# Group-norm reciprocal root moved to VectorE, engine programs reordered, and 84 filler matmuls in the first iteration

## The chip, the cores and the metric

The kernel runs on one core of a Trainium2 chip, written for its five engines directly: TensorE (PE: matmuls and transposes), VectorE (DVE), ScalarE (ACT), GpSimd (POOL) and SyncE (SP), which issues the DMAs. Each engine runs a program of its own, in order, and the programs meet at semaphores. The metric is the device time of one execution in microseconds (us).

## The reference

32 sequences of 64 tokens with 256 channels pass through two layers, all in float32.

```python
# layer 0: cross-attention with keys from the context and the tokens
h  = concat([ctx, x]);  q = x @ q_w + q_b;  k, v = h @ kv_w + kv_b     # 16 heads of 16
a  = softmax(where(mask, q @ k.T / 16, -inf)) @ v
a  = rmsnorm(a @ out_w + out_b + x) * postnorm_w
x  = gelu(a @ w1 + b1) @ w2 + b2 + x
# layer 1: a recurrence over the 64 tokens (32 heads of 8), then a gated feed-forward
xa = layernorm(x); sx = shift(xa) - xa
mw, mk, mv, mr, mg = tanh((xa + sx * maa_x) @ maa_w1) @ maa_w2
w  = exp(-exp(time_decay + tanh((xa + sx*(maa_w+mw)) @ decay_w1) @ decay_w2))
r, k, v = (xa + sx*(maa_i + m_i)) @ W_i.T ;  g = silu((xa + sx*(maa_g+mg)) @ Wg.T)
for l in tokens:  a = outer(k_l, v_l); y_l = r_l @ (u * a + s);  s = a + w_l * s
y  = (y - mean8(y)) * rsqrt(var8(y) + 1e-5) * gn_w + gn_b              # group norm by head
x  = x + (y * g) @ Wo.T
xc = layernorm(x); ...
x  = x + sigmoid(xr2 @ fWr.T) * (square(relu(xk2 @ fWk.T)) @ fWv.T)
```

## The kernel before

The sequences are cut into 8 groups of 4 (256 tokens, two tiles of 128 partitions). Each engine's program is a list of stage functions in a function `both(g0, g1, g2)`: one iteration does layer 0 of group g0 (the parts under `if a`), the recurrence of layer 1 of the group before it (`if b`), and the last part of layer 1 of the group before that (`if c`). `ahead` marks the q, k and v projections of the next group, which are made near the end of the iteration. There are ten iterations: `both(0, None, None)`, `both(1, 0, None)`, six full ones, and two that drain. The order of the work on an engine is written out by hand in that engine's `both`; what waits for what follows from the semaphores. The eight PSUM banks are shared in turn by the uses listed in `BANK_USES`; a use may begin when the use before it in the same bank has been read (`room`), and a reader waits for `full`.

What the change and the later steps touch:

- Group norm of the recurrence's output: TensorE's `variance` (L633) gives the variance of each head in bank 6; VectorE's `var_out` (L1234) copies it with eps added into `gv` (128x64); GpSimd's `group_power` (L1004) raises it to the power -0.5 into `g_rstd`; ScalarE's `widen` (L908) repeats each value 8 times into `g_wide` (128x512); TensorE's `turn_rstd` (L644) transposes that near the start of the next iteration, and VectorE's `group_norm` multiplies.
- Layer norm at the end of layer 0: VectorE's `mlp_out(1)` and `ln_var(0)` give the variance, GpSimd's `ln_power(0)` (L1000) the reciprocal root, which stands behind `group_power` in GpSimd's list, VectorE's `ln_norm(0)` (L1162) writes `xh`, and TensorE's `turn_xa` (L544) transposes it, behind the first two `scores` of the next iteration.
- The gate: `gate_proj` (L677) fills bank 7, ScalarE's `gate_tanh` and VectorE's `gate_out` (L1199) empty it, and `y_sum` (L615) fills the same bank afterwards.
- The norm before the MLP: `out_proj` (L505), then VectorE, ScalarE and GpSimd in turn make `nrm`, which `turn_norm` (L511) transposes and `mlp_up` (L515) multiplies with `w1`.
- Attention: `scores` (L461) gives each row's maximum (`row_max`, VectorE), `turn_max` (L475) transposes the maxima, SyncE's `place_max` (L315) writes them as a row of `q_stack`, and `scores_T` (L483) computes the scores again with the maximum taken off. The stacks `q_stack` and `k_stack` are put together by 12 DMAs (`stack_q`, `stack_k`).
- SyncE's list in the first iteration (L338 to L364) holds all weight loads; they stand between `stacks(0)` and `place_max(0)`.
- `qkv_lo`, made by three VectorE instructions at L1337, is what the first projections wait for.

Of the kernel before, what the change touches and what calls it, by code (L numbers as in the profile page):

```python
# [19 lines left out]
NH0, DH = 16, 16  # L20
# [4 lines left out]
P = 128  # L25
# [31 lines left out]
def build(nc, io):  # L57
# [5 lines left out]
    with ExitStack() as ctx:  # L63
# [39 lines left out]
        power = sb("power", [P, TT * NH1])  # L103
# [67 lines left out]
        gv, g_rstd = (sb(n, [P, TT * NH1]) for n in ("gv", "g_rstd"))  # L171
# [73 lines left out]
        sq_done, gpow_done, gwide_done = sem("sq_done"), sem("gpow_done"), sem("gwide_done")  # L245
# [28 lines left out]
        def _(sp):  # L274
# [75 lines left out]
            stacks(0)  # L350
            load_x(0)
            load_h(1)
            for dst, name in L0_LATER:
                sp.dma_start(dst[:], io[name]).then_inc(l0_w, 16)
            for dst, k, m in w1_parts:
                sp.dma_start(dst[:, :, :].rearrange("p h t -> p (h t)"),
                             io["w1"][:, k, m * 2 * T:(m + 1) * 2 * T]).then_inc(w1_in, 16)
            for dst, name in L1_LOADS:
                sp.dma_start(dst[:], io[name]).then_inc(l1_w, 16)  # L359
            place_max(0)  # L360
# [24 lines left out]
        def _(pe):  # L385
# [43 lines left out]
            def split_in(i, g):  # L429
# [3 lines left out]
                pe.wait_ge(hlo_done, g + 1)  # L433
# [250 lines left out]

            def both(g0, g1, g2):
# [16 lines left out]
                if a: turn_max(g0)  # L702
                if b: proj("v", 2, wv, g1); proj("k", 1, wk, g1)
# [9 lines left out]
                if a: scores_T(6, g0); scores_T(7, g0)  # L713
                if ahead: q_proj(g0 + 1)
                if c: ffn_recept(g2)
                if a: attend(1, g0)
                if b: v_rep(3, g1)
                if ahead: k_proj(0, g0 + 1)
                if b: v_rep(4, g1)
                if ahead: k_proj(1, g0 + 1)  # L720
                if b: v_rep(5, g1)
                if a: out_proj(g0)
                if c: ffn_value(g2)
                if b: v_rep(6, g1); gate_proj(g1); v_rep(7, g1)
                if a: turn_norm(g0)
                if b: y_sum(0, g1)
                if a: mlp_up(0, g0); mlp_up(1, g0); mlp_up(2, g0); mlp_up(3, g0)
# [12 lines left out]
            v_proj(1, 0)  # L740
            both(0, None, None)
# [10 lines left out]
        def _(act):  # L752
# [155 lines left out]
            def widen(g):  # L908
                act.wait_ge(gpow_done, g + 1)
                fn(g_wide.rearrange("p t (n s) -> p (t n) s", s=S),  # L910
                   g_rstd[:, :].unsqueeze(2).broadcast_to([P, TT * NH1, S]), ACT.Copy).then_inc(gwide_done, 1)

# [4 lines left out]
            def both(g0, g1, g2):  # L917
# [5 lines left out]
                if ahead: h_high(g0 + 1)  # L923
                if a: max_T(g0)
# [514 lines left out]
```

## Time and profile before

| | |
|---|---|
| median of 3 runs | 819.65 us (810.49 to 819.97) |
| the profiled execution | 814.3 us, of which the span from the first to the last instruction is 812.5 us |
| TensorE busy, matmuls | 624.0 us (77% of the span) |
| VectorE busy | 457.4 us (56%) |
| GpSimd busy | 310.9 us (38%) |
| mean granted TensorE clock | 0.840 of 2.4 GHz |

The durations come from the one profiled execution, which lies 5.35 us under the median. The granted clock takes two levels, full (1.00, 2.4 GHz) and half (0.50, 1.2 GHz); a figure between them is a mean over a stretch that holds both. Busy time of TensorE holds both levels too, so a busy engine may be at half speed.

### The profile page before, as it was taken

Reading aid. Unit: us, or ns where it says so; the run is one execution under the profiler, and the core shown is the slowest. Engines: PE = TensorE matmul, PEld = TensorE weight load, DVE = VectorE, ACT = ScalarE, POOL = GpSimd, SP = SyncE. Lnnn points to the kernel's source line nnn. Section 1 sums busy time; section 2 is a strip of 40 time slices with the busy share of each in tenths; the row PEclk is TensorE's granted clock in tenths of the full one; section 3 lists DMA queues with packets and bytes.
Section 4 is the critical chain, followed back from the end, with each engine's and each line's share of the span. In section 5 each row is a group of like instructions: output and inputs, shape, how many; then the busy total and the mean of one; then the engine's idle time right before and its main releaser. Section 6 shows DMA issues by size and latency. Waiting matters only on the chain.

```text
span 812.5 us, 10768 instructions
## 1 busy us (share of the span) xinstructions
PE 624.0 (77%) x3992; PEld 484.9 (60%) x3992; DVE 457.4 (56%) x759; ACT 258.5 (32%) x512; POOL 310.9 (38%) x190
## 2 busy tenths in 40 slices
PE   3147878797988799879979798879987995667524
PEld 2146856485676667667668567666766674545213
DVE  5125266826783468626874588445873767258412
ACT  3015314322444225322542244412542162223001
POOL 4020024443633453452634354254445243534350
PEclk9658879897999679895999799977998898979556
DMA  3995700920084004900093008500390000000000
GB/s 108 123 339 47 87 1 27 98 34 1 28 79 67 0 24 36 110 1 2 26 94 50 0 27 68 75 0 2 32 112 2 1 2 1 13 1 0 14 0 13
DMA packets 43765, 35.47 MB, mean 44 GB/s; under 512 B 28112, under 2 KB 33936, under 8 KB 43600
## 3 DMA queue, kind: packets, MB, share of 16 engines
q1 hardware_dynamic: 43152, 34.58, 31.0%
q8 instruction: 20, 0.33, 0.2%
q10 hardware_dynamic: 576, 0.42, 0.2%
q14 instruction: 17, 0.14, 0.1%
HBM read 13.71 MB, written 2.11 MB: 19 GB/s over the span
## 4 chain that ended last, share of the span: by engine, by line
PE 51%; DVE 17%; issue 13%; POOL 9%; SPq 4%; ACT 3%; DMA 2%; DVEq 0%; POOLq 0%; ACTq 0%
PE bank L527 7%; POOL g_rstd L1006 7%; PE bank L393 5%; PE bank L412 4%; PE bank L538 4%; PE bank L501 4%; PE bank L488 4%; SPq L359 3%; PE bank L621 2%; PE bank L471 2%; DVE kv L1226 2%; PE bank L440 2%; DVE kv L1222 2%; PE bank L421 2%; PE bank L403 2%
## 5 line engine op out<-in xcount | busy, mean ns | idle before, releaser
L1033 POOL TENSOR_TENSOR kv<-r,kv 128x512 f32<-128x512 f32 x64 | 90.5, 1419 | 73.8 <-DVE kv L1226 73.8
L1006 POOL TENSOR_TENSOR g_rstd<-gv,power 128x64 f32<-128x64 f32 x8 | 84.4, 10553 | 74.3 <-DVE gv L1236 74.3
L1226 DVE TENSOR_TENSOR_SCAN kv<-w_sh,kv 128x512 f32<-128x512 f32 x64 | 95.0, 1484 | 2.2
L1018 POOL TENSOR_TENSOR kv<-kv,xa 128x512 f32<-128x512 f32 x32 | 37.2, 1176 | 119.2 <-DVE kv L1191 118.7
L471 PE MATMUL bank<-k_stack,q_stack 128*128 128x128 f32 x256 | 49.7, 366 | 19.3 <-issue 17.3
L471 PEld LDWEIGHTS bank<-k_stack,q_stack 128*128 128x128 f32 x256 | 47.2, 280 | 24.1 <-issue 22.0
L538 PE MATMUL bank<-w,prob_T 128*128 128x256 f32 x256 | 60.2, 384 | 0.0
L538 PEld LDWEIGHTS bank<-w,prob_T 128*128 128x128 f32 x256 | 47.5, 190 | 14.7 <-issue 9.2
L1086 DVE TENSOR_REDUCE nmax<-bank 128x4 f32<-128x512 f32 x64 | 41.3, 683 | 21.0 <-PE bank L471 18.9
L1222 DVE TENSOR_TENSOR kv<-k,bank 128x504 f32<-128x504 f32 x64 | 42.6, 666 | 11.0 <-PE bank L613 11.0
L421 PE MATMUL bank<-ident,xh 128*128 128x128 f32 x64 | 14.2, 360 | 43.7 <-DVE xh L1164 43.7
L1191 DVE SCALAR_TENSOR_TENSOR kv<-bank,cols,sx 128x256 f32<-128x256 f32 x64 | 27.1, 476 | 31.8 <-PE bank L566 31.8
L488 PE MATMUL bank<-q_stack,k_stack 128*128 128x128 f32 x256 | 35.5, 284 | 10.6 <-DMA q_stack<-nmax_T 10.1
L777 ACT ACTIVATE prob_T<-bank 128x512 f32<-128x512 f32 x64 | 35.0, 596 | 27.1 <-PE bank L488 26.2
L488 PEld LDWEIGHTS bank<-q_stack,k_stack 128*128 128x128 f32 x256 | 33.6, 200 | 16.6 <-DMA q_stack<-nmax_T 10.4
L1164 DVE TENSOR_SCALAR xh<-x,mv,rstd_ln 128x256 f32<-128x256 f32 x32 | 18.5, 618 | 43.2 <-POOL rstd_ln L1002 42.9
L828 ACT ACTIVATE prob_T<-bank,b 128x256 f32<-128x256 f32 x64 | 26.9, 471 | 46.7 <-PE bank L527 46.7
L621 PE MATMUL bank<-kv,head_sum 128*32 128x512 f32 x128 | 22.0, 765 | 23.6 <-DVE gate L1201 19.5
L1232 DVE TENSOR_TENSOR yc<-bank,bonus 128x512 f32<-128x512 f32 x8 | 5.5, 692 | 59.8 <-PE bank L630 59.8
L421 PEld LDWEIGHTS bank<-ident,xh 128*128 128x128 f32 x64 | 9.1, 180 | 49.0 <-issue 25.0
L910 ACT ACTIVATE xc<-g_rstd 128x512 f32<-128x512 f32 x8 | 5.0, 629 | 87.1 <-POOL g_rstd L1006 87.1
L612 PE MATMUL bank<-v_hi,rep 128*128 128x512 f32 x64 | 31.8, 497 | 0.5 <-DVE kv L1222 0.5
(193 smaller groups left out, 1458.0 us busy)
## 6 DMA issues: line engine op xcount, KB each, us to landing
k_stack<-k_hi SPq DMA_DIRECT2D x32, 256.0 KB, 11.0
h_T<-in_h_T SPq DMA_DIRECT2D x8, 512.0 KB, 3.4
q_stack<-n_hi SPq DMA_DIRECT2D x32, 128.0 KB, 5.1
k_stack<-k_lo SPq DMA_DIRECT2D x16, 256.0 KB, 13.4
q_stack<-n_lo SPq DMA_DIRECT2D x16, 128.0 KB, 7.5
x_tok<-in_x SPq DMA_DIRECT2D x8, 256.0 KB, 3.4
out<-o SPq DMA_DIRECT2D x8, 256.0 KB, 2.2
w<-in_w SPq DMA_DIRECT2D x1, 1024.0 KB, 18.6
```

Of the source, the lines that this page charges most:

```text
L393: last = mm(psum(use)[:, m * T:(m + 1) * T], w[:, k, m * P:(m + 1) * P], x[:, k, :], start=k == 0, stop=k == H - 1)
L421: last = nc.tensor.transpose(psum(use)[:, h * T + t * P:h * T + (t + 1) * P], x[:, t, h * P:(h + 1) * P], ident[:, :])
L471: last = mm(psum(f"S{n}")[:, b * KEYS:(b + 1) * KEYS], q_stack[:, n, b, :, :].rearrange("p a l -> p (a l)"), k_stack[:, n, b * KEYS:(b + 1 ...
L488: last = mm(psum(f"ST{n}")[:, b * P:(b + 1) * P], k_stack[:, n, b * KEYS:(b + 1) * KEYS], q_stack[:, n, b, :, :].rearrange("p a l -> p (a ...
L527: last = mm(psum(f"m{n}")[:, j * T:(j + 1) * T], w[:, k, c:c + P], x[:, k, :], start=i == 0 and j == 0, stop=i == len(parts) - 1, skip_gro ...
L538: last = mm(psum(f"mlp{t}")[:, 0:C], hid[:, k, t * P:(t + 1) * P], w2[:, k, :], start=k == 0, stop=k == FC - 1)
L621: last = mm(psum("y")[32 * i:32 * i + 32, :], head_sum[:, part, :], kv[:, 4 * part + i, :, :].rearrange("p a l -> p (a l)"), start=part == ...
L1006: tt(g_rstd[:, :], gv[:, :], power[:, :], ALU.pow).then_inc(gpow_done, 1)
L1033: tt(states, r1[:, :, :, :].rearrange("p h b l -> p (h b) l"), states, mult).then_inc(rs_done, 1)
L1086: freed(nc.vector.tensor_reduce(nmax[:, n, :], psum(f"S{n}")[:, :].rearrange("p (j k) -> p j k", j=GB), AX.X, amax, negate=True), f"S{n}")
L1222: freed(tt(kv[:, t, :, 1:L], k1[:, :, :, 0:L - 1].rearrange("p h b l -> p (h b) l"), psum(f"vr{t}")[:, :].rearrange("p (a l) -> p a l", l= ...
L1226: nc.vector.tensor_tensor_scan(states, w_sh[:, :, :, :].rearrange("p h b l -> p (h b l)"), states, 0.0, mult, add).then_inc(state_done, 1)
```

## The change

1. `group_power` on GpSimd and `widen` on ScalarE go. VectorE gets a `widen` of its own right behind `var_out`: a first guess from the bits of the number, three Newton steps of three instructions each, and the copy to 128x512, each waiting for the one before by a semaphore.
2. TensorE's list: `v_rep(3)`, `attend(1)` earlier, `ffn_recept` later, `gate_proj` behind `turn_norm`, `y_sum(0)` between the halves of `mlp_up`. ScalarE's and VectorE's lists follow (`pick(1)` earlier, `k_low(1)` later). Only the first projection of a group now waits for `hlo_done`.
3. SyncE's first iteration: it waits for the stacks, loads `x_tok`, `out_w` and `w2`, places the maxima, and then loads `w1` and layer 1's weights. ScalarE's `h_high(1)` goes behind `max_T(0)`.
4. The start of VectorE's program: `qkv_low(0)` ahead of the larger memset.
5. `keep_warm(n)`: n matmuls of 128x512 into bank 7, which the first iteration doesn't use: 36 ahead of it, 20 behind `turn_max`, 8 ahead of `out_proj`, 20 behind it.

```diff
@@ SyncE
             stacks(0)
+            sp.wait_ge(k_in, 96)
             load_x(0)
-            load_h(1)
             for dst, name in L0_LATER:
                 sp.dma_start(dst[:], io[name]).then_inc(l0_w, 16)
+            place_max(0)
+            load_h(1)
             for dst, k, m in w1_parts:
...
             for dst, name in L1_LOADS:
                 sp.dma_start(dst[:], io[name]).then_inc(l1_w, 16)
-            place_max(0)
             load_h(2)
@@ TensorE
-                pe.wait_ge(hlo_done, g + 1)
+                if i == 0:
+                    pe.wait_ge(hlo_done, g + 1)
...
+            def keep_warm(n):
+
+                for _ in range(n):
+                    mm(bank[7][:, :], qkv_hi[:, 0, 0, 0:P], qkv_hi[:, 0, :, :].rearrange("p h c -> p (h c)"), start=True, stop=True)
...
                 if a: turn_max(g0)
+                if a and first(g0): keep_warm(20)
...
                 if a: scores_T(6, g0); scores_T(7, g0)
+                if b: v_rep(3, g1)
                 if ahead: q_proj(g0 + 1)
+                if a: attend(1, g0)
+                if b: v_rep(4, g1)
+                if ahead: k_proj(0, g0 + 1)
                 if c: ffn_recept(g2)
-                if a: attend(1, g0)
-                if b: v_rep(3, g1)
-                if ahead: k_proj(0, g0 + 1)
-                if b: v_rep(4, g1)
                 if ahead: k_proj(1, g0 + 1)
                 if b: v_rep(5, g1)
+                if a and first(g0): keep_warm(8)
                 if a: out_proj(g0)
+                if a and first(g0): keep_warm(20)
                 if c: ffn_value(g2)
-                if b: v_rep(6, g1); gate_proj(g1); v_rep(7, g1)
+                if b: v_rep(6, g1); v_rep(7, g1)
                 if a: turn_norm(g0)
+                if b: gate_proj(g1)
+                if a: mlp_up(0, g0); mlp_up(1, g0)
                 if b: y_sum(0, g1)
-                if a: mlp_up(0, g0); mlp_up(1, g0); mlp_up(2, g0); mlp_up(3, g0)
+                if a: mlp_up(2, g0); mlp_up(3, g0)
...
             v_proj(1, 0)
+            keep_warm(36)
             both(0, None, None)
@@ ScalarE
-                if ahead: h_high(g0 + 1)
+                if ahead and not first(g0): h_high(g0 + 1)
                 if a: max_T(g0)
+                if a and first(g0): h_high(g0 + 1)
...
-                if b: widen(g1)
@@ GpSimd
-                    group_power(g1)
                 if a: ln_power(0, g0)
@@ VectorE
+            def widen(g):
...
+                taken(dve, "var", g)
+                ts(g_rstd[:, :].bitcast(i32), gv[:, :].bitcast(i32), -0.5, float(0x5f3759df), mult,
+                   add).then_inc(newton_done, 1)
+                for n in range(3):
+                    k = g * 10 + 3 * n
+                    dve.wait_ge(newton_done, k + 1)
+                    tt(g_t[:, :], g_rstd[:, :], g_rstd[:, :], mult).then_inc(newton_done, 1)
+                    dve.wait_ge(newton_done, k + 2)
+                    stt(g_t[:, :], g_t[:, :], -0.5, gv[:, :], mult, mult).then_inc(newton_done, 1)
+                    dve.wait_ge(newton_done, k + 3)
+                    stt(g_rstd[:, :], g_t[:, :], 1.5, g_rstd[:, :], add, mult).then_inc(newton_done, 1)
+                dve.wait_ge(newton_done, g * 10 + 10)
+                nc.vector.tensor_copy(g_wide.rearrange("p t (n s) -> p (t n) s", s=S),
+                                      g_rstd[:, :].unsqueeze(2).broadcast_to([P, TT * NH1, S])
+                                      ).then_inc(gwide_done, 1)
...
-                if b: var_out(g1)
+                if b: var_out(g1); widen(g1)
                 if a: mlp_out(1, x1[:, par, :, :], g0); ln_var(0, g0)
...
+            nc.vector.memset(power[:, :], -0.5).then_inc(setup, 1)
+            qkv_low(0)
+            nc.vector.memset(k_stack[0:DH, :, :].bitcast(f32), 0.0).then_inc(setup, 1)
...
+            qkv_low(1)
             dve.wait_ge(mask_in, 16)
             dve.wait_ge(mask_done, 1)
             ts(mask[:, 0:L], mask_i[:, :], 0, MASKED, ALU.is_equal, mult).then_inc(setup, 1)
...
+            qkv_low(2)
```

## Rows read from the trace of the kernel before

**Rows 1.** The page, part 1 (busy time of each engine) and part 5 (costliest groups).

```profile
PE 624.0 (77%) x3992; PEld 484.9 (60%) x3992; DVE 457.4 (56%) x759; ACT 258.5 (32%) x512; POOL 310.9 (38%) x190
...
L1006 POOL TENSOR_TENSOR g_rstd<-gv,power 128x64 f32<-128x64 f32 x8 | 84.4, 10553 | 74.3 <-DVE gv L1236 74.3
```

**Rows 2.** Timeline around the end of a middle iteration: start, duration, instruction, idle before it.

```profile
261.45 0.23 DVE L1236 TENSOR_SCALAR gv<-bank 128x64 f32<-128x64 f32 x1
...
265.00 0.42 DVE L1140 TENSOR_TENSOR x<-bank,x 128x256 f32<-128x256 f32 x1 [3.33 <-PE bank L538]
...
266.21 0.17 DVE L1159 TENSOR_SCALAR vare<-mv 128x2 f32<-128x2 f32 x1
...
272.27 0.70 POOL L1002 TENSOR_TENSOR rstd_ln<-vare,power 128x2 f32<-128x2 f32 x1
...
272.34 0.63 ACT L910 ACTIVATE xc<-g_rstd 128x512 f32<-128x512 f32 x1 [10.60 <-POOL g_rstd L1006]
...
273.01 0.74 DVE L1164 TENSOR_SCALAR xh<-x,mv,rstd_ln 128x256 f32<-128x256 f32 x2 [5.88 <-POOL rstd_ln L1002]
...
273.88 1.11 PE L421 MATMUL bank<-ident,xh 128*128 128x128 f32 x4 [5.20 <-DVE xh L1164]
```

**Rows 3.** Stages of the same stretch: busy time of each engine, then granted TensorE clock.

```profile
264.00:268.00 4.00, 4.00 (x33) 3.90 (x31) 1.96 (x7) 0.00 (x0) 4.00 (x1) 1.00 0.00 0
...
268.00:273.90 5.90, 0.70 (x8) 0.57 (x6) 0.89 (x3) 0.63 (x1) 4.97 (x2) 0.71 0.00 0
...
273.90:290.50 16.60, 16.60 (x58) 12.32 (x58) 9.80 (x19) 3.79 (x8) 2.31 (x2) 0.50 0.00 0
```

**Rows 4.** Timeline of TensorE, later in the iteration that follows.

```profile
296.44 1.12 PE L575 MATMUL bank<-thg,maa_w2g 32*128 32x256 f32 x4 [1.02 <-DVE v_lo L1197]
...
330.64 0.47 PE L403 MATMUL bank<-part_hi,wg_hi 128*128 128x256 f32 x2 [1.18 <-DVE xh L1257]
...
335.98 1.93 PE L621 MATMUL bank<-kv,head_sum 128*32 128x512 f32 x8 [2.77 <-DVE gate L1201]
...
345.64 1.07 PE L621 MATMUL bank<-kv,head_sum 128*32 128x512 f32 x8
```

**Rows 5.** Timeline of VectorE and ScalarE beside that.

```profile
320.33 0.68 DVE L1222 TENSOR_TENSOR kv<-k,bank 128x504 f32<-128x504 f32 x1 [1.88 <-PE bank L613]
...
329.81 0.68 DVE L1257 SCALAR_TENSOR_TENSOR xh<-xh,bank 128x512 f32<-128x512 f32 x1
...
330.73 0.91 ACT L796 ACTIVATE prob_T<-prob_T,rms 128x256 f32<-128x256 f32 x2 [1.78 <-POOL rms L993]
```

**Rows 6.** Waits of TensorE in the last two iterations: us in total, times, longest.

```profile
PE bank L421 <- DVE xh L1164: 8.9, 1, 8.9
...
PE bank L649 <- ACT xc L910: 11.6, 1, 11.6
```

**Rows 7.** Timeline of TensorE in the first iteration.

```profile
18.13 0.63 PE L448 MATMUL bank<-h_hi,qkv_hi 128*128 128x512 f32 x2
...
18.60 0.62 PE L448 MATMUL bank<-h_hi,qkv_lo 128*128 128x512 f32 x2
...
40.39 7.06 PE L471 MATMUL bank<-k_stack,q_stack 128*128 128x128 f32 x32 [17.34 <-issue]
...
58.78 3.68 PE L488 MATMUL bank<-q_stack,k_stack 128*128 128x128 f32 x16 [10.13 <-DMA q_stack<-nmax_T]
...
76.02 1.97 PE L412 MATMUL bank<-out_w,att_T 128*128 128x256 f32 x8 [0.51 <-issue]
...
82.08 0.65 PE L421 MATMUL bank<-ident,prob_T 128*128 128x128 f32 x4 [4.10 <-ACT prob_T L796]
```

**Rows 8.** Timeline of SyncE's queue in the first iteration.

```profile
51.47 0.60 SPq L317 DMA_DIRECT2D q_stack<-nmax_T  x1
```

**Rows 9.** Timeline of the start, VectorE beside GpSimd.

```profile
7.01 2.35 POOL L997 TENSOR_TENSOR h_lo<-h_T,h_hi 128x1024 fp32r<-128x1024 f32 x1 [2.77 <-ACT h_hi L898]
...
7.95 1.46 DVE L1329 TENSOR_SCALAR mask<-mask_i 32x64 fp32r<-32x64 int32 x1 [2.33 <-DMA mask_i<-in_mask]
```

## What the change should do to the time

> **What bounds the kernel now.** I read the page first: TensorE has the largest busy time, 624 us, and the costliest single instruction is GpSimd's power, 10.55 us for a 128x64 tile, eight times [rows 1]. Busy time doesn't say whether that power is on the path, so next comes the timeline around it. There the reader sees a queue: the variance is in SBUF at 261.68, the power runs until 272.3, and behind it in GpSimd's list stands the small layer-norm power of 0.70 us, whose input was ready at 266.38 (266.21 plus 0.17). VectorE's `xh` and then TensorE's `turn_xa` wait for that, TensorE for 5.20 us [rows 2]. The third view is the granted clock: full until that wait, and half for the 16.6 us after it, in which TensorE is busy throughout [rows 3]. So the stall is paid twice, once as idle time and once in matmuls of twice the length. Last come the smaller waits of the same iteration: 1.02 us at `mix_gate`, 1.18 at `gate_proj`, 2.77 at `y_sum`, after which 8 matmuls of one kind take 1.93 us against 1.07 later [rows 4]. TensorE and the waits that stop it set the end. Eight power instructions, with their queue, are the largest single item.
>
> **The power goes to VectorE.** An instruction on 128x64 takes VectorE 0.23 us, a link to the next about 0.05 (265.00 to 266.38 holds several that are linked) [rows 2]: ten of them 2.8 us. The copy to 128x512 took ScalarE 0.63 [rows 2]; I take the same. `widen` is then 3.4 us, an estimate. It stands between `var_out`, which ends at 261.68, and `mlp_out(1)`, which starts at 265.00 after VectorE has been idle for 3.33 us [rows 2]: it fits that gap to within 0.1 us. If each link cost as much as a 128x256 instruction, 0.42 [rows 2], `widen` would be 4.8 and stick out by 1.5 us; it can't cost less than nothing in the gap. Behind it the layer norm runs on: variance at 266.4, GpSimd at once, 0.70, `xh` 0.74, ready at about 268.0. TensorE came to `turn_xa` at 268.68 (273.88 less 5.20) [rows 2]. So the 5.20 us go entirely, or 3.7 with the long links, and `turn_rstd` finds `g_wide` ready too. It happens at the start of iterations 2 to 7: six times 5.2, or 31 us.
>
> **The clock after it.** If no stall comes, the clock should stay up. Then the 16.6 us at half speed would be 8.3 for TensorE alone. But VectorE is busy for 9.80 us of them [rows 3], with row maxima, mixes and the layer norm of the older group, on which TensorE depends; the stretch can't become shorter than that, so at most 6.8 us come back and at least none. The end of none is real: waits of about 1 us on VectorE stand in this stretch already [rows 4] and there will be more when TensorE is fast. I take 4, a little over the middle, since the two rows around the stall [rows 3] show the level following the stall. Six times 4 is 24 us.
>
> The Trainium skill (TensorE: Matmul & The Clock Gate, section "HAM oscillation — how this bites in real kernels") says the same of a wait that recurs with every tile: each one throttles the array anew. By it alone the whole 6.8 would return, as the stall was the only long one there, and the time would be that of the second rival below; the row of VectorE's busy time is why I don't go so far.
>
> **The last two iterations.** There TensorE waits 8.9 us for `xh` and 11.6 us for `g_wide` [rows 6]. For the first, what is left is the layer-norm chain of 1.38, 0.70 and 0.74 us with some 0.3 of links [rows 2]: 5.8 go. For the second, 10.55 and 0.63 are replaced by 3.4: 8 go. Together 14; with long links 11.
>
> **The new order in the body.** `y_sum` no longer stands in front of `mlp_up`, so its wait of 2.77 us for `gate_out` [rows 4] is covered by two parts of `mlp_up`. `gate_proj` no longer waits 1.18 us for `value_gated` in place, but it stands behind `turn_norm`, which waits for `nrm`; ScalarE finished that at 331.64, one microsecond after `gate_proj` could start [rows 4, 5]. So TensorE will now wait at `turn_norm`, for 2 to 3 us unless VectorE gets there earlier. It does, by a little: `v_rep(3)` ahead of `q_proj` removes VectorE's idle 1.88 us [rows 5], and `attend(1)` without `ffn_recept` in front lets `att_out(1)` follow. The moves of `pick(1)`, `k_low(1)` and the dropped wait on `hlo_done` serve that; I give them no price. The sum of the two waits, 4.0 us, is the upper bound. The lower one is zero: the wait only changes its place and is followed by half speed again. I take 3, because `mlp_up` no longer has both the gate and `y_sum` in front of it. Iterations 1 to 7: 21 us (0 to 28).
>
> **The first iteration.** `scores` ended at 47.45 (40.39 plus 7.06) [rows 7], `place_max` was issued at 51.47, behind all the weight loads [rows 8], and its data came at 58.78, under their traffic [rows 7]. Now it goes out as soon as the maxima are there, and the weights behind it. That is worth up to about 6 us at `scores_T`. The start: `qkv_low(0)` comes earlier, but the 17.34 us before `scores` are the stack DMAs [rows 7], and those still begin behind the same setup; I give it 0.5. The fillers: two matmuls of 128x512 follow each other after 0.47 us at full clock (18.13 to 18.60) [rows 7], 0.235 each, and by the two levels 0.47 at half. The 36 are 8.5 to 17 us inside the 17.34: they cost nothing, and most likely they end too early to warm `scores`. The first 20 are 4.7 to 9.4 us behind `turn_max`. The maxima then need between the 0.60 of the issue [rows 8] and the 7.3 that they took under traffic; with an empty queue I take 3, so the fillers stick out by 2 to 6 and give part of the gain of `place_max` away; the clock that they bring returns some of it, as the 16 matmuls of `scores_T` took 3.68 us at half speed [rows 7]. The 8 take 1.9 us at a place where TensorE waits only 0.51 us [rows 7]: a loss of 1.4. The last 20 take 4.7 in a wait of 4.10 [rows 7], a loss of 0.6, and they keep `mlp_up` fast, worth about 2.5 (the wait of 2.77 shows such a loss after it [rows 4]). The weights of layer 1, now behind `place_max`, are needed only in iteration 1. Altogether I take 7, between a loss of 3 and a gain of 10.
>
> The Trainium skill (same page, section "What's actually happening") speaks against the 36: the throttled state is the default and only activity lifts it, so what ended long before the next work doesn't count. Before, the idle 17.34 us were followed by 32 matmuls of 0.22 us each at the half level [rows 7], which agrees.
>
> **The sum.** 31 + 24 + 14 + 21 + 7 = 97 us off the profiled execution's 814.3 gives 717. Against the median of 819.65 that is 12.5% less, and against the fastest run of before still over 11%. Two per cent, 16 us, is about what a measurement here can tell from no change.
>
> **Rivals.**
> - *Only the bare waits go.* VectorE takes over as the pace at the start of each iteration, the clock falls there as before, and the new order only moves a wait. 31 + 14 + 7, with 4 from the order: 56, or 758 us. For it: the 9.80 us of VectorE's work in 16.6 [rows 3], plus 3.4 more per iteration. Against it: VectorE is only 56% busy over the span [rows 1].
> - *All of the clock comes back*, and both waits of the body: 31 + 41 + 14 + 28 + 10 = 124, or 690 us. It needs VectorE without a gap.
> - *VectorE is held by GpSimd during `widen`: slower.* A 32x64 instruction took VectorE 1.46 us and ended just as GpSimd's 2.35 us instruction did [rows 9]. If each of the ten links were held like that, `widen` would be 15.2 us, 11.9 over its gap; `xh` would come 11.2 us late where it was 5.2 late: six times 6 lost, and some 10 in the last two iterations. With 7 and 9 gained in the first iteration and the body, 844 us. The iterations lose from a link of 0.86 us on (a `widen` of 9.2: the gap of 3.33, the 0.7 to spare and the 5.2), the whole kernel from about 1.1. Against it: GpSimd has nothing to do between its last `read_state` and the variance, as it was idle for 74.3 us before its eight powers [rows 1].
> - *The change doesn't do what it says:* `xh` waits for something else, or the fillers delay all; nothing of size moves, some 810 us. The rows show one queue and one releaser, so this is small.
>
> The Trainium skill (GPSIMD Engine Reference, section "Specifications") says that GpSimd shares its SBUF interfaces with VectorE and that instructions with two SBUF inputs contend, as nine of the ten steps are. By that rule the held links could happen; the time would be the 844 us of the third rival.
>
> **How the numbers follow.** Chances: the forecast, 690 to 745, 0.70; bare waits 0.17; all of the clock 0.06; held VectorE 0.03; nothing of size 0.04. The range runs from 686 (all the upper bounds but for a few us) to 768 (the bare waits with long links: 758 plus six times 1.5). Faster by over 2%: the first three, 0.93; within 2%: 0.04; slower: 0.03.
>
> **What would show it.** Right: the group of the power gone from GpSimd and its busy time near 226 us (310.9 less 84.4); VectorE near 484; ten instructions of about 0.25 us after each `var_out`; no wait of TensorE on `xh`; full clock in the first 10 us of an iteration; a wait at `turn_norm` of 2 to 3 us and none at `y_sum`. Wrong: links of 0.4 us and more; a new wait of TensorE on `nmax` or `kv` in the first 15 us with the clock at half; iterations over 83 us where they were about 90; `scores_T` of the first iteration not before 57 us.

## The result and the profile after

The changed kernel takes 726.17 us (median of 4, 718.67 to 728.21) beside 818.96 for the kernel before: a ratio of 0.8871 [0.8784, 0.8957] (in brackets, here and below, the 95% interval), where 717 us was forecast. Measured a second time it took 720.38 (6 runs, 718.54 to 725.52) beside 811.53, 0.8924 [0.8862, 0.8986].

The profiled execution took 728.21 us. First its page: busy times, the granted clock in 40 slices, and the one power that is left on GpSimd (before: [rows 1]).

```profile
PE 607.2 (84%) x4076; PEld 476.6 (66%) x4076; DVE 481.0 (66%) x847; ACT 253.6 (35%) x504; POOL 228.0 (31%) x182
...
PEclk9959795999999999997799999999999999879555
...
L1011 POOL TENSOR_TENSOR rstd_ln<-vare,power 128x2 f32<-128x2 f32 x16 | 11.1, 697 | 141.0 <-DVE vare L1163 141.0
```

The group of 84.4 us is gone, and between the first iterations and the end only two slices have the clock under 8. Next the timeline around the end of a middle iteration (before: [rows 2]).

```profile
251.09 0.20 DVE L1249 TENSOR_SCALAR g_rstd<-gv 128x64 int32<-128x64 int32 x1
251.32 0.22 DVE L1254 TENSOR_TENSOR g_t<-g_rstd 128x64 f32<-128x64 f32 x1
...
253.65 0.43 DVE L1260 COPY xc<-g_rstd 128x512 f32<-128x512 f32 x1
254.38 0.42 DVE L1144 TENSOR_TENSOR x<-bank,x 128x256 f32<-128x256 f32 x1 [0.29 <-PE bank L540]
...
255.83 0.69 POOL L1011 TENSOR_TENSOR rstd_ln<-vare,power 128x2 f32<-128x2 f32 x1 [11.77 <-DVE vare L1163]
...
256.56 0.74 DVE L1168 TENSOR_SCALAR xh<-x,mv,rstd_ln 128x256 f32<-128x256 f32 x2
...
257.86 0.62 PE L422 MATMUL bank<-ident,xh 128*128 128x128 f32 x4
258.32 0.60 PE L651 MATMUL bank<-ident,xc 128*128 128x128 f32 x4
```

Ten steps and the copy take 2.99 us (251.09 to 254.08), and VectorE still idles 0.29 behind them. GpSimd takes the layer-norm power as soon as `vare` is there, and TensorE waits at neither transpose. The 16.6 us that follow, by stages (before: the third of [rows 3]), and then the start of iteration 4:

```profile
257.01:273.60 16.59, 14.96 (x91) 11.27 (x89) 15.15 (x33) 4.95 (x11) 4.18 (x4) 1.00 0.00 1
331.80:336.00 4.20, 2.96 (x28) 2.82 (x26) 1.85 (x4) 1.02 (x2) 0.00 (x0) 1.00 0.01 4
336.00:352.00 16.00, 14.86 (x50) 9.55 (x50) 10.63 (x25) 2.77 (x6) 2.49 (x3) 0.55 0.00 1
```

Full clock with VectorE 91% busy in the first; half the clock in the last. The waits of TensorE in iteration 3 (257 to 332 us; total, times, longest; before: [rows 2, 4]):

```profile
PE bank L422 <- ACT prob_T L809: 2.4, 1, 2.4
PE bank L577 <- DVE v_lo L1201: 1.1, 1, 1.1
PE bank L554 <- DVE bonus L1185: 0.8, 1, 0.8
```

The three rows are the longest. The wait for `xh` is gone, those for the gate have become one of 2.4 us at `turn_norm` (the first row). Read from such timelines, this is the length of each iteration, from its first `scores` matmul to the next one's; the tail is iteration 7 and the two calls behind it. The kernels named e1 to e10 are those of the next section.

```
us                       start   it.0   it.1   it.2   it.3   it.4   it.5   it.6   tail   span
before                   40.39  61.79  79.51  85.98  90.66  89.23  86.02  88.22  190.7  812.5
after                    41.25  62.66  79.10  74.00  74.79  80.57  74.19  72.76  167.1  726.4
after, second time       41.47  53.10  79.55  74.87  74.79  80.56  74.27  72.77  167.1  718.5
e1 Newton only           41.87  62.15  79.54  75.64  77.12  83.05  75.63  76.74  171.5  743.2
e2 order only            40.83  62.45  79.21  82.76  81.81  84.94  81.99  81.98  192.3  788.3
e3 Newton and order      40.28  61.19  77.18  76.19  74.40  75.93  74.53  73.71  168.2  721.6
e4 wait filled           40.30  61.38  78.65  82.73  80.98  91.33  83.39  82.02  186.3  787.1
e5 no fillers            41.39  56.73  78.12  74.87  74.78  80.59  74.20  72.71  167.1  720.5
e5 no fillers, again     40.98  57.88  77.17  76.22  74.24  78.59  73.93  73.75  167.1  719.9
e6 q apart               41.09  54.12  77.59  74.80  74.72  80.56  74.21  72.73  167.5  717.3
e7 VectorE written out   41.55  53.14  79.14  76.20  74.40  73.99  74.84  73.75  167.2  714.2
e8 fillers in it.1       40.77  55.07  74.59  74.04  74.75  79.57  76.09  73.83  168.5  717.2
e9 fillers in the tail   41.18  56.92  77.69  74.88  74.78  79.74  73.90  74.65  156.0  709.7
e10 four steps           41.46  53.69  77.17  74.97  74.79  74.77  73.93  73.88  154.4  699.1
```

Iterations 2 to 6 gained 63.8 us in the profiled execution, the tail 23.6, iteration 1 0.4; start and first iteration together lost 1.7, and the second time gained 7.6. All gains by iteration are against the one profiled execution of the kernel before (814.3 us); where its runs beside an experiment were faster (medians of 807 to 812), such a gain is on the high side, and the ratios are the surer measure.

### The profile page after: what moved, and what is told of

Its sections match the earlier page's. It is cut to its first block, busy times and chain, and to the rows that moved or that the text cites. A ratio compares the mean times of both kernels' runs of the same rounds, so it can differ in the third digit from the quotient of the medians.

```text
span 726.4 us, 10988 instructions
## 1 busy us (share of the span) xinstructions
PE 607.2 (84%) x4076; PEld 476.6 (66%) x4076; DVE 481.0 (66%) x847; ACT 253.6 (35%) x504; POOL 228.0 (31%) x182
## 4 chain that ended last, share of the span: by engine, by line
PE 47%; DVE 21%; issue 16%; POOL 6%; ACT 5%; DMA 3%; SPq 1%; ACTq 0%; DVEq 0%; POOLq 0%
PE bank L394 6%; PE bank L540 5%; DVE kv L1230 4%; PE bank L503 4%; PE bank L490 3%; PE bank L413 3%; POOL kv L1038 2%; DMA k_stack<-k_lo 2%; DVE kv L1226 2%; PE bank L450 2%; PE bank L404 2%; PE bank L568 2%; PE bank L690 2%; PE bank L422 2%; DVE kv L1195 2%
## 5 line engine op out<-in xcount | busy, mean ns | idle before, releaser
L1011 POOL TENSOR_TENSOR rstd_ln<-vare,power 128x2 f32<-128x2 f32 x16 | 11.1, 697 | 141.0 <-DVE vare L1163 141.0
L473 PE MATMUL bank<-k_stack,q_stack 128*128 128x128 f32 x256 | 38.6, 305 | 15.3 <-issue 12.1
L473 PEld LDWEIGHTS bank<-k_stack,q_stack 128*128 128x128 f32 x256 | 35.9, 219 | 19.8 <-issue 16.1
L490 PEld LDWEIGHTS bank<-q_stack,k_stack 128*128 128x128 f32 x256 | 32.1, 191 | 6.2 <-DVE sel L1110 3.3
L490 PE MATMUL bank<-q_stack,k_stack 128*128 128x128 f32 x256 | 33.7, 275 | 0.5 <-DVE sel L1110 0.5
L1211 DVE SCALAR_TENSOR_TENSOR ruk<-k,cols,r 128x256 f32<-128x256 f32 x16 | 23.6, 1512 | 14.7 <-ACT r L870 14.7
L1006 POOL TENSOR_TENSOR h_lo<-h_T,h_hi 128x1024 fp32r<-128x1024 f32 x8 | 18.8, 2349 | 45.3 <-ACT h_hi L911 45.3
L529 PE MATMUL bank<-n_hi,w_hi 128*128 128x256 f32 x128 | 23.8, 313 | 7.3 <-issue 7.3
L817 ACT ACTIVATE xa<-bank,cols 128x256 f32<-128x256 f32 x16 | 8.2, 560 | 60.7 <-PE bank L422 60.7
L529 PEld LDWEIGHTS bank<-n_hi,w_hi 128*128 128x128 f32 x128 | 20.1, 217 | 13.3 <-issue 13.3
## 6 DMA issues: line engine op xcount, KB each, us to landing
k_stack<-k_hi SPq DMA_DIRECT2D x32, 256.0 KB, 11.4
```

Source lines behind the costliest of these rows:

```text
L473: last = mm(psum(f"S{n}")[:, b * KEYS:(b + 1) * KEYS], q_stack[:, n, b, :, :].rearrange("p a l -> p (a l)"), k_stack[:, n, b * KEYS:(b + 1 ...
L490: last = mm(psum(f"ST{n}")[:, b * P:(b + 1) * P], k_stack[:, n, b * KEYS:(b + 1) * KEYS], q_stack[:, n, b, :, :].rearrange("p a l -> p (a ...
L529: last = mm(psum(f"m{n}")[:, j * T:(j + 1) * T], w[:, k, c:c + P], x[:, k, :], start=i == 0 and j == 0, stop=i == len(parts) - 1, skip_gro ...
```

## The experiments

**e1, the power alone on VectorE.** The kernel before with `widen` as in the change; order and first iteration stay.

```diff
-                    group_power(g1)
...
-                if b: var_out(g1)
+                if b: var_out(g1); widen(g1)
```

> The kernel before with one part of the change: the Newton steps on VectorE in place of GpSimd's power and ScalarE's widen. The lists of the other engines, SyncE's order and the start stay as before, and there are no fillers. Theory (the power's queue costs its wait and the half clock after it): 9 to 12 us from each of iterations 2 to 7 and 11 to 14 from the last two, 65 to 85 us in all, so a ratio of 0.90 to 0.92, and nothing in the first two iterations. Rival 1 (only the bare waits go): 31 and 14, 45 us, 0.945. Rival 2 (the new order of TensorE's list is needed for the gain): under 30 us, above 0.96.

Measured: 742.56 us, 0.9213 [0.9141, 0.9284], at the edge of the theory's range; iterations 2 to 6 gain 10.4 each in the mean, the tail 19.2. In iteration 3 no wait for `xh` is left, while the wait for the gate still has its 2.8 us. 10.4 is twice the stall of 5.20, so more than the bare wait went; the first rival's 0.945 lies outside the interval.

**e2, the order alone.** The kernel before with the body's new order on TensorE, ScalarE and VectorE, and the power still on GpSimd.

```diff
-                if b: v_rep(6, g1); gate_proj(g1); v_rep(7, g1)
+                if b: v_rep(6, g1); v_rep(7, g1)
                 if a: turn_norm(g0)
+                if b: gate_proj(g1)
...
```

> The kernel before with only the new order in the bodies of TensorE, ScalarE and VectorE (the gate behind turn_norm, y_sum between the halves of mlp_up, v_rep and attend earlier, ffn_recept and the second k_low later, one wait on hlo_done). Power, widen, first iteration and start as before. The prediction's term was 3 us for each of seven iterations, 21 us, 0.975. Rival (the wait only moves from y_sum to turn_norm, as iteration 1 of the changed kernel suggests, which is 0.4 us shorter): 0 to 7 us, 0.99 to 1.00.

Measured: 789.37, 0.9798 [0.9718, 0.9877]: 5.3 us in each of the iterations 2 to 6 in the mean, 0.3 in iteration 1, and a loss of 1.6 in the tail. The stall for `xh` is still 5.2, the gate's is gone, and `turn_norm` waits 2.4.

**e3, both of them.** The kernel before with the edits of e1 and e2; what the change does to the first iteration is left out.

> The kernel before with two of the change's three parts: the power as Newton steps on VectorE, and the new order in the body. What is left out is all that the change does to the first iteration and its prologue (place_max ahead of the weight loads, the setup's order, the 84 fillers). By the prediction's sum it lacks the term of 7 us alone: about 725 to 730 where the changed kernel takes 718 to 726, ratio to before 0.89 to 0.91, and the first iteration lasts about 61 us where the changed kernel needs 53. Rival, that the changes to the first iteration are worth nothing or cost time: within 2 us of the changed kernel's ratio, 0.892.

Measured: 725.10 (723.41 to 729.12), 0.9002 [0.8955, 0.9048], and a first iteration of 61.19 us as expected. On top of e1 the order brings (75.6+77.1+83.1+75.6+76.7 less 76.2+74.4+75.9+74.5+73.7) a fifth of 13.4, 2.7 us an iteration, and 3.3 in the tail; but 7.1 of the 13.4 are iteration 4's, where the clock fell in e1 and not in e3 (see e7). The two parts don't simply add: 10.4 and 5.3 apart, 13.1 together. Against the changed kernel's 0.8924 the part in the first iteration is worth about 0.008 of the ratio, 6 us; but the two ratios are from two chips and their intervals overlap, so the 6 us aren't shown.

**e4, the stall stays and is filled.** The kernel before, with 22 matmuls that nobody reads ahead of the `turn_xa` that waits. It separates the clock from the idle time: the power stays where it was.

```diff
+                if a and c: keep_warm(22)
                 if b: turn_xa(g1)
```

> The kernel before, power and all, with 22 filler matmuls of 128x512 into bank 7 in front of turn_xa in iterations 2 to 7, where TensorE waits 5.2 us for xh; 22 of 0.235 us are 5.2. The wait stays; only TensorE is busy in it. Theory (the half clock after the wait is a cost of its own): the granted clock stays full there, and 3 to 7 us come back in each of six iterations, 18 to 42 us, a ratio of 0.95 to 0.98. Rival (VectorE sets the pace there, the clock is of no account): no change, 0.995 to 1.005, with the clock full all the same. Second rival (fillers hold up turn_xa): slower by up to 1 us each.

Measured: 796.68, 0.9873 [0.9779, 0.9968]: some 10 us (3 to 18), less than the theory's 18 to 42 and more than its rival's nothing. TensorE's timeline in iteration 3, and the stages up to `turn_xa` and behind it:

```profile
263.90 5.24 PE L688 MATMUL bank<-qkv_hi 128*128 128x512 f32 x22
269.26 0.65 PE L421 MATMUL bank<-ident,xh 128*128 128x128 f32 x4
```
```profile
263.06:269.26 6.20, 6.09 (x32) 4.84 (x31) 0.86 (x3) 0.63 (x1) 5.30 (x2) 1.00 0.00 0
269.26:285.86 16.60, 14.19 (x82) 10.52 (x82) 15.42 (x33) 5.25 (x11) 4.82 (x5) 1.00 0.01 1
```

The transpose comes no earlier, and yet the clock is full behind it, where it was half [rows 3]. In the profiled execution, the fastest of its four (788.93 us), iterations 2 to 6 gain 3.9 in the mean: 3.3, 9.7, 2.6 and 6.2, and a loss of 2.1 in iteration 4, where TensorE waits 1.4 us for `nmax` and the clock falls after all. So work in the wait holds the clock. What the clock alone is worth is less sure: 3.9 an iteration in that execution, but 0.4 to 3.0 by the interval of the ratio, spread over six iterations.

**e5, without the 84 fillers.** The changed kernel with the four `keep_warm` calls taken out, measured twice, the second time beside the changed kernel.

> The changed kernel without its 84 fillers. Theory (the first iteration is held at mlp_up by the DMAs of the q stack, so that fillers decide nothing): the same time within 0.5%, since 36 and 8 and the last 20 lie ahead of that wait, and at most 2 us slower through scores_T and attend at half clock, all of it swallowed by the wait at mlp_up. Rival (the fillers carry the first iteration): 4 to 8 us slower, a ratio to the kernel before 0.005 to 0.01 above that of the changed kernel.

> The changed kernel without its 84 fillers, beside the changed kernel on one chip. Theory that the fillers cost: 5 to 6 us less than the changed kernel (ratio between them about 0.993), all of it in the first iteration, 56 to 58 us against 62 to 63. Rival, that the fillers are free and the earlier difference was one of transfers: both within 2 us of each other.

Measured: 721.46 (0.8943 [0.8874, 0.9012]), then 721.36 (0.8912 [0.8842, 0.8983]) beside 720.38 for the changed kernel. The first ratio lies 0.007 above the changed kernel's 0.8871, as the rival had it, but the intervals overlap, and beside the changed kernel the times are within 1 us. So the fillers cost nothing, and what they are worth can't be told from these times. Without them, in the second:

```profile
51.74 3.68 PE L490 MATMUL bank<-q_stack,k_stack 128*128 128x128 f32 x16 [2.51 <-DMA q_stack<-nmax_T]
...
81.88 1.19 PE L529 MATMUL bank<-n_hi,w_hi 128*128 128x256 f32 x4 [4.49 <-issue]
```

and with them, in the profiled execution of the changed kernel:

```profile
20.84 8.35 PE L690 MATMUL bank<-qkv_hi 128*128 128x512 f32 x36
...
49.16 7.14 PE L690 MATMUL bank<-qkv_hi 128*128 128x512 f32 x20
56.14 1.90 PE L490 MATMUL bank<-q_stack,k_stack 128*128 128x128 f32 x16
...
85.77 1.20 PE L529 MATMUL bank<-n_hi,w_hi 128*128 128x256 f32 x4 [7.26 <-issue]
```

The 20 fillers delay `scores_T` by 4.4 us and double its speed; some 10 us later both kernels are at the same place (`q_proj` of the next group at 62.96 without them, 62.81 in the changed kernel's second profile). The 36 end at 29.2 us, 12 us ahead of `scores`, which still take 7.06. With the last 20, `mlp_up` takes 5.7 to 5.8 us in five of seven profiles and 7.25 and 8.39 in the other two; without them it takes 8.27 and 7.23.

**after_again and e6, whose wait is it ahead of `mlp_up`?** The changed kernel once more, and the same with q's two halves in memory of their own (`n_hi` and `n_lo` lie on `v_hi` and `v_lo` instead).

```diff
-        q_hi, q_lo = n_hi, n_lo
+        q_hi, q_lo = sb("q_hi", [P, H, T], f32r), sb("q_lo", [P, H, T], f32r)
...
-                if not final(g):
-                    act.wait_ge(q_in, (g + 2) * 96)
...
```

> The changed kernel itself, as the control for the three that follow, which differ from it in one thing each. Ratio to before 0.88 to 0.90. If the 7.26 us wait of ScalarE for the query stack in the first iteration comes from the fillers, it is here again, with mlp_up of that iteration starting near 85.8 and the first iteration 62 to 63 us long; if it was a slow transfer of that one execution, mlp_up starts near 80 and the iteration is 57 to 58 us. In iteration 4 (from about 331 us) the pause of VectorE ahead of nmax (2.35 us) and the half clock behind it are expected again at about the same place if they come from the back edge of VectorE's loop; otherwise they are elsewhere or gone.

> The changed kernel with the two halves of q in memory of their own, so that the MLP's input halves n_hi and n_lo no longer wait until the query stack has been copied out of the shared memory. If that wait sets mlp_up in the first iteration: no wait of ScalarE ahead of n_hi, mlp_up some 5 to 7 us earlier than in the changed kernel's profile, the whole kernel 5 to 7 us faster (ratio between them about 0.991). If it is covered or another thing is late at the same place: within 2 us of the changed kernel. The other iterations don't move.

Measured: 720.38 for the changed kernel, 719.64 (712.73 to 725.37, 0.8881 [0.8809, 0.8954]) with q apart: the same time. The two profiles had little to remove, since the long wait came in neither. What ScalarE waits for in the first profile of the changed kernel, SyncE's queue beside it, `mlp_up` in the second profile, and then what ScalarE waited for in the kernel before:

```profile
84.83 0.84 ACT L833 ACTIVATE n_hi<-bank,cols 128x256 fp32r<-128x256 f32 x2 [7.27 <-DMA q_stack<-n_lo]
```
```profile
69.95 5.48 SPq L301 DMA_DIRECT2D q_stack<-n_lo  x2
```
```profile
79.06 0.71 PE L529 MATMUL bank<-n_hi,w_hi 128*128 128x256 f32 x4 [0.98 <-issue]
```
```profile
83.35 0.84 ACT L820 ACTIVATE n_hi<-bank,cols 128x256 fp32r<-128x256 f32 x2 [1.32 <-DMA q_stack<-n_lo]
```

The MLP's input shares its memory with q, and may be written only when the next group's query stack has been copied out of it. That this wait sets `mlp_up` is seen from when the last of these copies lands. With the sharing and the change's order of loads it lands at 78.19, 79.08, 79.33, 80.08, 80.86 and 84.75 us in six profiles, and each time `mlp_up` starts 1.02 us later, after waits of 1.43, 1.86, 3.25, 2.50, 4.49 and 7.26; where it lands at 77.69, the wait is 0.98. With q apart the wait is 0.97 in both profiles, and in e10 `mlp_up` starts 0.07 us before the landing. The kernel before stood at the same edge: its copies landed at 83.27, and `mlp_up` started at 84.29.

From the first issue to that landing the copies take 10.4 to 12.1 us in the five profiles with the old order of loads, and 11.4 to 18.4 in the nine with the new one. In the first profile the half clock behind the wait adds to its cost: `mlp_up` takes 8.39 us at a mean clock of 0.65, in the second 5.77 at 1.00. The 6.3 us more of wait and these 2.6 are nearly all of the 9.3 us by which the second profile comes to iteration 1 earlier.

**e7, VectorE's loop written out.** The changed kernel; VectorE's list has no branch back.

```diff
-            with dve.Fori(2, GROUPS - 2, 2) as i:
+            for i in range(2, GROUPS - 2, 2):
```

> The changed kernel with VectorE's loop over the iterations written out, so that its list has no branch back. If the 6 us by which iteration 4 is longer than its neighbours come from that branch (a pause of 2.35 us ahead of nmax, TensorE waiting 1.24 us, then half clock): iteration 4 takes 74 to 76 us instead of 80.6 and the kernel is 5 to 7 us faster (ratio between them about 0.992). If the pause is fetching of instructions whatever the list looks like, pauses of 1 to 2 us come at other places and the time is the same within 2 us, or longer.

Measured: 716.05, 0.8873 [0.8812, 0.8934], 4.3 us under the changed kernel beside it, with overlapping intervals; iteration 4 takes 73.99. Its start in the changed kernel, VectorE and then TensorE:

```profile
335.04 1.29 DVE L1090 TENSOR_REDUCE nmax<-bank 128x4 f32<-128x512 f32 x2 [2.35 <-issue]
```
```profile
335.79 1.26 PE L473 MATMUL bank<-k_stack,q_stack 128*128 128x128 f32 x8 [1.24 <-DVE nmax L1090]
338.19 2.07 PE L554 MATMUL bank<-bonus,maa_w 128*128 128x256 f32 x4 [1.14 <-DVE bonus L1185]
```

and with the loop written out, TensorE:

```profile
326.09 1.98 PE L473 MATMUL bank<-k_stack,q_stack 128*128 128x128 f32 x16
328.89 1.12 PE L554 MATMUL bank<-bonus,maa_w 128*128 128x256 f32 x4 [0.81 <-DVE bonus L1185]
```

The pause is the branch's: all twelve profiles with the loop have one of 1.9 to 2.6 us at this `nmax`, where the branch back falls; with the list written out, e7 and e10 have none. The Trainium skill (Runtime: NRT & Kernel Launch, section "Instruction fetch mechanics") says that a taken branch can leave the engine waiting for its instructions to be fetched; the trace agrees so far as the engine sits idle for 2.35 us just there, though it doesn't show the fetch itself. What the pause costs is the clock. In e3 it is 2.37 us, TensorE waits 1.26 and 1.14, the clock stays (1.12 us at L553 for the work that takes 2.07 above), and iteration 4 lasts 75.93; in the changed kernel it lasts 80.57. In e3:

```profile
335.65 1.12 PE L553 MATMUL bank<-bonus,maa_w 128*128 128x256 f32 x4 [1.14 <-DVE bonus L1174]
```
```profile
333.40:349.40 16.00, 13.22 (x69) 9.32 (x69) 14.27 (x31) 4.23 (x9) 5.37 (x5) 1.00 0.01 2
```

The 6.6 us that e7 gained in iteration 4 came with 1.3 lost in iteration 2. The kernel before had the pause too (2.12 us), behind the longer wait for `xh` and at half clock, where TensorE didn't wait for this `nmax`.

**e8, fillers in iteration 1.** The changed kernel with 9 more fillers at the one wait for `nmax` there.

```diff
-                if a: scores(2, g0); scores(3, g0); scores(4, g0); scores(5, g0)
+                if a: scores(2, g0); scores(3, g0)
+                if a and b and not c: keep_warm(9)
+                if a: scores(4, g0); scores(5, g0)
```

> The changed kernel with 9 more fillers, of 0.24 us each, between scores(3) and scores(4) of iteration 1 alone, where TensorE waits 1.97 us for nmax and runs at half clock for some 15 us afterwards. If the fall of the clock behind a wait of 2 us is what costs: scores and maa behind it run at full clock, iteration 1 lasts 74 to 77 us instead of 79.5, the kernel is 3 to 5 us faster. If VectorE sets the pace there (it is busy with casts and maxima from 94 to 103 us and TensorE waits for its bonus tile next): the waits grow by what the matmuls save, and the time is the same within 2 us.

Measured: 719.20, 0.8915 [0.8861, 0.8968]: no difference that the times can tell, though iteration 1 of the profile fell to 74.59 as expected. The same place without them (second profile of the changed kernel) and with them:

```profile
98.85 1.26 PE L473 MATMUL bank<-k_stack,q_stack 128*128 128x128 f32 x8 [1.97 <-DVE nmax L1090]
101.27 2.04 PE L554 MATMUL bank<-bonus,maa_w 128*128 128x256 f32 x4 [1.16 <-DVE bonus L1185]
```
```profile
97.99 2.28 PE L690 MATMUL bank<-qkv_hi 128*128 128x512 f32 x9
100.12 1.26 PE L473 MATMUL bank<-k_stack,q_stack 128*128 128x128 f32 x8
102.54 1.10 PE L554 MATMUL bank<-bonus,maa_w 128*128 128x256 f32 x4 [1.16 <-DVE bonus L1187]
```

The wait is filled, the next one of 1.16 remains, and here the clock survived it. In e10, with the same nine, it fell at that wait (1.81 us at L554), and iteration 1 took 77.17. Two profiles can't say how often it holds.

**e9, fillers in the last two iterations.** The changed kernel with `keep_warm` into a bank that is unused by then, 94 matmuls at ten places, for example:

```diff
-                if b: turn_xa(g1)
+                if b: tail(11); turn_xa(g1)
...
-                if b: y_sum(1, g1)
+                if b: tail(14); y_sum(1, g1)
```

> The changed kernel with fillers of 0.24 us at the waits of the last two iterations alone, 47 in the one and 47 in the other, each set a little shorter than the wait in front of which it stands (11 ahead of turn_xa where TensorE waits 3.0 us, 14 ahead of the second y_sum where it waits 3.9 us, and so on). The tail from 664 us on runs at half clock with some 22 us of matmuls. If the clock can be held by fillers there: full clock in the tail, those matmuls in 11 us, the tail 6 to 12 us shorter, the whole kernel 708 to 714 us. If the clock doesn't hold, the fillers take 0.47 us each and stick out of the waits: the tail becomes 3 to 10 us longer. If another engine sets the pace of the tail: the same time within 2 us.

Measured: 711.99 (705.61 to 713.63), 0.8808 [0.8757, 0.8859], beside e8's 719.20 on the same chip; the tail takes 156.0 instead of 167.1. One stage and two places without the fillers (second profile of the changed kernel), then two stages and the same two places with them:

```profile
678.00:688.00 10.00, 4.94 (x14) 2.85 (x14) 3.80 (x14) 0.63 (x1) 0.00 (x0) 0.50 0.00 0
```
```profile
675.21 1.93 PE L623 MATMUL bank<-kv,head_sum 128*32 128x512 f32 x8 [3.95 <-POOL kv L1038]
686.61 1.12 PE L651 MATMUL bank<-ident,xc 128*128 128x128 f32 x4 [3.34 <-DVE xc L1260]
```

```profile
678.00:688.00 10.00, 9.15 (x43) 6.47 (x41) 4.48 (x15) 1.73 (x3) 0.00 (x0) 1.00 0.00 0
688.00:698.00 10.00, 8.59 (x38) 6.64 (x38) 5.18 (x16) 1.02 (x2) 0.70 (x1) 1.00 0.00 0
```
```profile
671.17 3.47 PE L690 MATMUL bank<-qkv_hi 128*128 128x512 f32 x14
676.09 1.06 PE L623 MATMUL bank<-kv,head_sum 128*32 128x512 f32 x8 [1.45 <-POOL kv L1044]
681.73 2.97 PE L690 MATMUL bank<-qkv_hi 128*128 128x512 f32 x12
685.23 0.66 PE L651 MATMUL bank<-ident,xc 128*128 128x128 f32 x4 [0.53 <-DVE xc L1266]
```

The clock is full where it stood at half without them, and the real matmuls of a chain that nothing overlaps take little over half the time (1.06 for 1.93, 0.66 for 1.12). The waits that are left at these places show that the fillers there didn't stick out.

**e10, four steps together:** the changed kernel with the edits of e6 to e9.

> The changed kernel with four steps together: the halves of q in memory of their own, VectorE's loop written out, the 9 fillers in iteration 1, and the fillers at the waits of the last two iterations. If each keeps what its profile showed alone: first iteration 53 to 54 us, iteration 1 74 to 75, iteration 4 74 instead of 80.6, tail 156 instead of 167; together a span near 699 us, time 698 to 704, ratio to before 0.86 to 0.875. If the places influence one another (VectorE's written-out list puts its pauses elsewhere, or a fuller clock only moves the wait on), 705 to 712.

Measured: 700.82 (699.46 to 701.75), 0.8685 [0.8636, 0.8734], as expected and the fastest of all. Its page:

```profile
PE 610.1 (87%) x4179; PEld 482.1 (69%) x4179; DVE 476.6 (68%) x847; ACT 253.9 (36%) x504; POOL 226.3 (32%) x182
...
PEclk9859997999999999999999999999999998999999
```

## Why the prediction was right, and where its terms were off

- **The stall for `xh` (31 us) and the clock behind it (24).** The mechanism and the sum came out: 9.2 an iteration forecast, 10.4 in e1. `widen` took 2.99 us (forecast 3.4) and fits its gap, and the clock stays full where the stall is gone. How the sum splits is not settled: e4 gives the clock alone 3.9 in its profiled execution, which would leave 6.5 for a wait of 5.20; its ratio gives the clock less, and so the wait more. That less came back than the 6.8 of a full return fits the reason given: VectorE is busy for 15.15 of the 16.59 us behind the transpose. The Trainium skill's rule on recurring waits (TensorE: Matmul & The Clock Gate, "HAM oscillation — how this bites in real kernels") agrees in its direction with e4 (a clock of 0.50 behind the stall, 1.00 behind the filled one); the whole 6.8 that it would have given back didn't come there.
- **The order of the body (21).** The mechanism was seen rightly: a wait of 2.4 us at `turn_norm` (forecast 2 to 3), none at `y_sum`. Worth 2.7 an iteration on top of the power, where 3 was taken, though more than half of that hangs on iteration 4. Alone (e2) it was worth 5.3, above the 4.0 that the prediction called the upper bound; the bound counted the two waits and not the clock behind them, and that this is the rest isn't shown. Iteration 1 gained 0.4 instead of 3 (2.3 in e3): as before it starts with a wait of 1.97 us for `nmax`, behind VectorE's weight casts, and runs at half clock, which the sum left out.
- **The last two iterations (14).** Iteration 7 and these were put at 12.2 and 14, 26.2 together; the tail gained 23.6. TensorE still waits 3.0 and 3.3 us for `xh` and `xc`, as forecast, but the clock is at 0.50 to 0.67 in most of the last 50 us, before and after. e9 shows the 11 us that lay there.
- **The first iteration (7, between a loss of 3 and a gain of 10).** This is the term that was off in the profiled execution, where it lost 1.7. The step that failed is the path: the prediction counts what `scores_T` gains, and of the weights of layer 1, moved behind `place_max`, it says that they are needed only in iteration 1. True of the weights; but `mlp_up` waits for the copies of the next group's query stack, as it did, barely, in the kernel before, and these now begin while the weights are still moving (320 GB/s in the 5 us in which they begin, 69 in e3). They landed at 84.75 us where before it was 83.27, and `mlp_up` waited 7.26. Where they landed at 77.69 (second time) start and first iteration gained 7.6. That the weights' traffic slows the copies is likely, and not shown alone: it was the same the second time (333 GB/s), when they took 11.4 us and not 18.4. The fillers were costed about rightly, delay and return cancelling each other; they don't explain the loss, since without them the wait was 1.86 and 4.49.
- **Iteration 4.** The prediction named a new wait on `nmax` with the clock at half as a sign of being wrong. It came, in this one iteration: the pause at the branch back of VectorE's loop, some 6 us that no term of the sum holds.
- **The rivals.** The bare waits alone would have been 758; e1's 10.4 for a stall of 5.20 and the clock rows refute it. VectorE wasn't held by GpSimd: the steps follow each other after 0.23 to 0.27 us. GpSimd was idle meanwhile (11.77 us ahead of its layer-norm power), so what it would do to them when busy, no run here shows.

With the short wait the execution's gain is 7.6 + 0 + 62.9 + 23.6 = 94 us, beside 97; with the long one 86, both against the same execution of the kernel before. That 94 comes so near is in part luck: iterations 2 to 6 gave 62.9 where 61 was forecast although iteration 4 lost some 6 us, and iteration 1 and the tail gave 5.6 less than their 29.2. What decides in an execution how long the copies take stays open: e6 took the dependence away, but its times spread as widely as the changed kernel's.

## What to carry to other kernels

A wait of TensorE that is followed by half clock costs more than its length (10.4 us an iteration for a stall of 5.20 here); filling the wait and leaving its cause separates idle time from clock, if the times are close enough to tell. When loads are moved behind an urgent one, look at which transfers they will now run beside, and which buffer is held until these have landed. Fillers paid where the matmuls themselves are links of a chain that nothing overlaps, as in the tail here (11 us), and not measurably where a transfer was late anyway.

## What was not expected of the hardware

- In iteration 4 the pair of waits for `nmax` and `bonus` (1.24 to 1.40 us, then 1.14) was followed by 16 us at a clock of 0.54 to 0.57 in six profiles (the changed kernel twice, e5, e6, e8, e9) and by a full clock in one (e3), while the 2.4 us at `turn_norm`, with TensorE busy throughout behind them, were followed by 6 us at about 0.7. No run here shows what tips it.
- A loop's branch back cost VectorE 1.9 to 2.6 us at one place, and some 6 us of iteration 4 where the clock fell behind it.
- One instruction of 128x64 on GpSimd took 10.55 us as a power; ten arithmetic steps of that size and a copy to 128x512 on VectorE took 2.99, to the same end.
